# First layer of a twelve-stage sequence model: order of the first loads, statistics in two parts, Pool's work in pieces

### What is the reference?

```python
def _rmsnorm(x, g):
    return x * jax.lax.rsqrt(jnp.mean(x * x, axis=-1, keepdims=True) + EPS_RMS) * g

def _gla(h, Wq, Wk, Wv, Wg, Wo):
    q = _l2norm((h @ Wq).reshape(B, T, N_HEADS, D_K))
    k = _l2norm((h @ Wk).reshape(B, T, N_HEADS, D_K))
    v = (h @ Wv).reshape(B, T, N_HEADS, D_V)
    alpha = jax.nn.sigmoid(h @ Wg).reshape(B, T, N_HEADS, D_K)

    def step(S, inp):
        a_t, k_t, v_t, q_t = inp
        S = a_t[..., None] * S + k_t[..., None] * v_t[..., None, :]
        o_t = jnp.einsum('bhkv,bhk->bhv', S, q_t)
        return (S, o_t)
    ...
    return o @ Wo
```

### What does the change do?

The first loads are issued in another order: eight tiles of x, the key and query weights, a group of small ones (norm weight, two constants, Wo), the gate and value weights, the other 24 tiles of x; each part has its own semaphore. The other weights and constants move to the loads issued in `gla`. Statistics and norm factors of the first eight tiles are made ahead of the steps, those of the others by VectorE within the first round of steps, with Pool's two powers after sequences 0 and 1. The norm weight multiplies in ScalarE's copy of the transposed tokens, in place of the four scalings of weights. Four of VectorE's five memsets go to Pool. Pool scales queries and subtracts gates in eight pieces each, and TensorE waits for a piece of each in every step.

```diff
+EARLY = 8
...
-            for dst, src in g.first:
-                sp.dma_start(dst, src).then_inc(g.loaded, 16)
+            sp.dma_start(xs[:, 0:EARLY, :], g.x_in[:, 0:EARLY, :]).then_inc(g.x_loaded[0], 16)
+            for kind in "kq":
+                sp.dma_start(*g.w_loads[kind]).then_inc(g.w_loaded[kind], 16)
+            for dst, src in g.small_loads:
+                sp.dma_start(dst, src).then_inc(g.small_loaded, 16)
+            for kind in "zv":
+                sp.dma_start(*g.w_loads[kind]).then_inc(g.w_loaded[kind], 16)
+            sp.dma_start(xs[:, EARLY:NTILE, :], g.x_in[:, EARLY:NTILE, :]).then_inc(g.x_loaded[1], 16)
...
-            dve.wait_ge(g.loaded, 16 * len(g.first))
-            for t in range(NTILE):
+            dve.wait_ge(g.x_loaded[0], 16)
+            for t in range(EARLY):
                 dve.bn_stats(st[:, t, :], g.x[:, t * P:(t + 1) * P]).then_inc(stats, 1)
...
+            if first(s) and c == 0:
+                pe.wait_ge(g.w_loaded[kind], 16)
...
-            act.activation(hT[k][:, :], PB[:, 0:256], ACT.Copy).then_inc(h_ready, 1)
+            if first(s):
+                act.wait_ge(g.small_loaded, 16 * len(g.small_loads))
+            act.activation(hT[k][:, :], PB[:, 0:256], ACT.Copy, scale=g.g_attn[:, 0:1]).then_inc(h_ready, 1)
         if kind == "z":
+            if c == 0 and not first(s):
+                act.wait_ge(lna_ready, at(s - 1, HP - 1))
...
+    def dve_statistics(dve, n):
+
+        tiles = range(EARLY + 4 * n, EARLY + 4 * n + 4)
+        if n == 0:
+            dve.wait_ge(g.x_loaded[1], 16)
+        for t in tiles:
+            dve.bn_stats(st[:, t, :], g.x[:, t * P:(t + 1) * P]).then_inc(stats, 1)
+        dve.wait_ge(stats, 4 * n + 4)
+        for t in tiles:
+            dve.bn_aggr(g.mv[:, 2 * t:2 * t + 2], st[:, t, :]).then_inc(aggr, 1)
...
+    def pool_norm_first(pool, part, turn):
+        pool.wait_ge(var_ready, turn + 1)
+        pool.tensor_tensor(g.rs[:, part], norm_t[:, part], g.neg_half[:, part], ALU.pow).then_inc(rs_ready, 1)
...
-            pe.wait_ge(qs_ready, s * 2 + 1)
-        if hp == 2:
-            pe.wait_ge(qs_ready, s * 2 + 2)
+        pe.wait_ge(qs_ready, at(s, hp))
...
-        if hp == 0:
-            pe.wait_ge(lna_ready, s + 1)
+        pe.wait_ge(lna_ready, at(s, hp))
+        if first(s) and hp == 0:
+            pe.wait_ge(cleared, 1)
...
+        if first(s) and hp < 2:
+            dve.wait_ge(zeroed, 2 * hp + 2)
...
+        if s is None and 1 <= step <= 6:
+            dve_statistics(dve, step - 1)
+        if s is None and step == 7:
+            dve.wait_ge(aggr, NTILE - EARLY)
+            dve_norm_start(dve, late, 1)
+        if first(s) and step == 5:
+            dve_norm_second(dve, late, 1)
+        if isinstance(s, int) and s == 1 and step == 5:
+            dve_norm_end(dve, late, 1)
...
-            norm.vector(dve)
-            for w in (g.Wq, g.Wk, g.Wv, g.Wg):
-                dve.tensor_scalar(w[:, :], w[:, :], g.g_attn[:, 0:1], None, ALU.mult).then_inc(prep, 1)
-            dve.memset(SC, 0.0)
-            for b in R:
-                dve.memset(mid[b][:, 4 * P:6 * P], 0.0)
-                ins = dve.memset(sT[b][:, :, :].rearrange("p h c -> p (h c)"), 0.0)
-            ins.then_inc(zeroed, 1)
-            dve.wait_ge(zeroed, 1)
+            dve_norm_start(dve, early, 0)
+            dve.memset(SC, 0.0).then_inc(cleared, 1)
+            dve_norm_second(dve, early, 0)
+            dve_norm_end(dve, early, 0)
             in_steps(dve, dve_body, dve_end)
...
-            norm.gpsimd(pool)
+            pool_norm_first(pool, early, 0)
+            pool_norm_second(pool, early, 0)
+            for b in R:
+                pool.memset(mid[b][:, 4 * P:6 * P], 0.0).then_inc(zeroed, 1)
+                pool.memset(sT[b][:, :, :].rearrange("p h c -> p (h c)"), 0.0).then_inc(zeroed, 1)
...
-                for heads in (slice(0, 4), slice(4, HEADS)):
+                for hp in range(HP):
+                    rows = tok["q"][k][:, :, hp * P:(hp + 1) * P].rearrange("p t (h d) -> p t h d", d=DK)
+                    pool.tensor_tensor(rows, rows, rnq[:, :, 2 * hp:2 * hp + 2].unsqueeze(3).broadcast_to([P, 2, 2, DK]),
+                                       ALU.mult).then_inc(qs_ready, 1)
...
-                pool.tensor_tensor(lna[k], lna[k], az[:, :, :], ALU.subtract).then_inc(lna_ready, 1)
+                for hp in range(HP):
+                    ch = slice(hp * P, (hp + 1) * P)
+                    pool.tensor_tensor(lna[k][:, :, ch], lna[k][:, :, ch], az[:, :, ch], ALU.subtract).then_inc(lna_ready, 1)
...
+            sequence(0, 0)
+            pool_norm_first(pool, late, 1)
+            sequence(1, 1)
+            pool_norm_second(pool, late, 1)
+            with pool.Fori(0, NSEQ // 2 - 1) as i:
                 for k in R:
+                    sequence(i * 2 + (2 + k), k)
...
-            pe.wait_ge(prep, 4)
-            pe.wait_ge(zeroed, 1)
             in_steps(pe, pe_body, pe_end)
```

More of the change, by code:

```diff
@@ L134, in halves @@
     return ap.rearrange("p (a b) -> p a b", a=2)
+EARLY = 8
 def load(nc, g):
-    g.loaded = nc.alloc_semaphore("loaded")
+    g.x_loaded = [nc.alloc_semaphore(f"x_loaded{n}") for n in range(2)]
+    g.w_loaded = {kind: nc.alloc_semaphore(f"w_loaded_{kind}") for kind in "kqzv"}
+    g.small_loaded = nc.alloc_semaphore("small_loaded")
     sig = Signals(nc, "load")
     sb = Space(nc, "load")
-    st = sb("st", [P, NTILE, 6])
+    st = sb("st", [P, EARLY, 6])
     stats = sig("stats")
@@ L145, in load @@
     made = sig("made")
+    xs = g.x[:, :].rearrange("p (t d) -> p t d", d=P)
     with nc.Block() as block:
@@ L148, in _ @@
         def _(sp):
-            for dst, src in g.first:
-                sp.dma_start(dst, src).then_inc(g.loaded, 16)
+            sp.dma_start(xs[:, 0:EARLY, :], g.x_in[:, 0:EARLY, :]).then_inc(g.x_loaded[0], 16)
[6 more added lines that the diff above has]
+            sp.dma_start(xs[:, EARLY:NTILE, :], g.x_in[:, EARLY:NTILE, :]).then_inc(g.x_loaded[1], 16)
         @block.gpsimd
         def _(pool):
+            pool.memset(g.neg_half[:, :], -0.5)
             pool.memset(g.ident[:, :], 0.0).then_inc(made, 1)
-            pool.memset(g.neg_half[:, :], -0.5)
             pool.memset(g.ones[:, :], 1.0)
@@ L163, in _ @@
         def _(dve):
-            dve.wait_ge(g.loaded, 16 * len(g.first))
-            for t in range(NTILE):
+            dve.wait_ge(g.x_loaded[0], 16)
+            for t in range(EARLY):
                 dve.bn_stats(st[:, t, :], g.x[:, t * P:(t + 1) * P]).then_inc(stats, 1)
-            dve.wait_ge(stats, NTILE)
-            for t in range(NTILE):
+            dve.wait_ge(stats, EARLY)
+            for t in range(EARLY):
                 dve.bn_aggr(g.mv[:, 2 * t:2 * t + 2], st[:, t, :]).then_inc(aggr, 1)
@@ L251, in gla @@
     R = range(2)
-    norm = Norm(g, sb, sig, eps2=1e-6)
+    early, late = slice(0, EARLY), slice(EARLY, NTILE)
+    norm_t = sb("norm_t", [P, NTILE])
+    stats, aggr = sig("stats"), sig("aggr")
+    var_ready, rs_ready, var2_ready, rs2_ready, rs12_ready = (sig(n) for n in ("var", "rs", "var2", "rs2", "rs12"))
     hn = sb("hn", [P, 2, P])
@@ L267, in gla @@
     f64, f128 = [sb(f"f64{k}", [P, KQ, 2, 64]) for k in R], [sb(f"f128{k}", [P, KQ, P]) for k in R]
+    st = mid[1][:, 0:NTILE * 6].rearrange("p (t k) -> p t k", k=6)
     sT = [sb(f"sT{k}", [P, 2, 3 * P]) for k in R]
     oT = [sb(f"oT{k}", [P, HP, SEQ]) for k in R]
-    prep, zeroed, later_loaded = sig("prep"), sig("zeroed"), sig("loads")
+    cleared, zeroed, later_loaded = sig("cleared"), sig("zeroed"), sig("loads")
     names = ["hn", "hp", "h", "zp", "zm", "za", "ze", "zl", "lna", "kp", "qp", "sq", "ss", "bound", "rnk", "rnq", "vp", "v",
@@ L405, in dve_result, with dve_norm_start, dve_norm_second, dve_norm_end @@
         dve.tensor_tensor(g.y[:, seq_cols(s)], PB[:, 0:256], g.y[:, seq_cols(s)], ALU.add).then_inc(y_ready, 1)
+    var = g.mv[:, :].rearrange("p (t k) -> p t k", k=2)[:, :, 1]
+    def dve_statistics(dve, n):
[7 more added lines that the diff above has]
+            dve.bn_aggr(g.mv[:, 2 * t:2 * t + 2], st[:, t, :]).then_inc(aggr, 1)
+    def dve_norm_start(dve, part, turn):
+        dve.tensor_scalar(norm_t[:, part], var[:, part], LN_EPS, None, ALU.add).then_inc(var_ready, 1)
+    def dve_norm_second(dve, part, turn):
+        dve.wait_ge(rs_ready, turn + 1)
+        dve.tensor_tensor(norm_t[:, part], var[:, part], g.rs[:, part], ALU.mult).then_inc(var2_ready, 1)
+        dve.wait_ge(var2_ready, 3 * turn + 1)
+        dve.tensor_tensor(norm_t[:, part], norm_t[:, part], g.rs[:, part], ALU.mult).then_inc(var2_ready, 1)
+        dve.wait_ge(var2_ready, 3 * turn + 2)
+        dve.tensor_scalar(norm_t[:, part], norm_t[:, part], 1e-6, None, ALU.add).then_inc(var2_ready, 1)
+    def dve_norm_end(dve, part, turn):
+        dve.wait_ge(rs2_ready, turn + 1)
+        dve.tensor_tensor(g.rs12[:, part], g.rs2[:, part], g.rs[:, part], ALU.mult).then_inc(rs12_ready, 1)
```

(53 more changed lines are left out.)

### What does the profiler show before the change?

One profiled execution on the slowest core, in us unless ns is written; L12 is line 12 of the kernel. 1 busy time (PEld: TensorE's weight loads), 2 busy tenths in 40 slices (PEclk: granted clock), 3 DMA queues, 4 the chain that ended last, 5 costly groups with the idle time before them and its releaser, 6 DMA issues. The chain is left out here.

```text
span 2772.7 us, 47493 instructions
## 1 busy us (share of the span) xinstructions
PE 2133.4 (77%) x15968; PEld 1480.9 (53%) x15968; DVE 1794.6 (65%) x4213; ACT 1330.4 (48%) x2849; POOL 1220.9 (44%) x1099
## 2 busy tenths in 40 slices
PE   2799889898979688059299996859999999852780
PEld 0466566665668467047245554745556666541560
DVE  3678777777766756211467773848988889847113
ACT  2565646465634247023245554736666666620223
POOL 2453535344411000735422212557877778710663
PEclk9899999999999567579679998979999999965785
DMA  6400000000001000122333331000000000000113
GB/s 200 107 1 2 2 2 1 2 2 1 1 17 53 0 0 1 49 57 67 92 95 84 81 103 52 0 0 1 0 0 0 0 0 0 0 31 0 44 44 95
DMA packets 103467, 89.44 MB, mean 32 GB/s; under 512 B 12060, under 2 KB 90166, under 8 KB 103222
## 3 DMA queue, kind: packets, MB, share of 16 engines
q1 hardware_dynamic: 96150, 72.67, 9.5%
q0 software_dynamic: 7168, 14.73, 1.7%
HBM read 59.02 MB, written 40.96 MB: 36 GB/s over the span
## 5 line engine op out<-in xcount | busy, mean ns | idle before, releaser
L3264 POOL TENSOR_SCALAR mb_w<-mb_duT,mb_bT 128x256 f32<-128x256 f32 x512 | 467.9, 933 | 116.8 <-PE bank L3274 85.4
L3199 DVE TENSOR_TENSOR_SCAN mb_hs<-mb_dA,bank 128x512 f32<-128x512 f32 x256 | 301.0, 1206 | 34.6 <-issue 24.9
L3293 PE MATMUL bank<-mb_hc,ident 128*128 128x512 f32 x512 | 256.1, 624 | 15.7 <-DVE mb_hc L3209 15.4
L38 POOL TENSOR_TENSOR scrap<-ones 128x1 f32<-128x1 f32 x64 | 12.5, 195 | 575.4 <-DVE gla_ss L390 365.5
L3255 ACT ACTIVATE mb_dA<-mb_delta,mb_A 128x255 f32<-128x255 f32 x512 | 217.2, 498 | 8.4 <-DVE mb_hs L3199 8.2
L2421 DVE TENSOR_REDUCE ra_mx<-bank 128x2 f32<-128x512 f32 x256 | 163.9, 687 | 59.7 <-PE bank L2275 57.2
L2003 ACT ACTIVATE e_hid<-bank,e_b 128x512 f32<-128x512 f32 (+1 forms) x128 | 79.1, 635 | 256.0 <-PE bank L2047 178.0
L2511 ACT ACTIVATE ra_pT<-bank 128x512 f32<-128x512 f32 x256 | 141.2, 600 | 112.9 <-PE bank L2297 112.7
L3274 PE MATMUL bank<-ident,mb_w 128*128 128x128 f32 x1024 | 150.0, 280 | 34.4 <-DVE mb_hs L3199 26.3
L502 DVE TENSOR_TENSOR gla_mid<-bank,gla_ex 128x512 f32<-128x512 f32 x128 | 88.3, 690 | 128.4 <-ACT gla_ex L490 128.4
L518 DVE COPY_PREDICATED gla_sT<-c_seen,bank 128x768 f32<-128x768 int32 x128 | 130.1, 1017 | 36.5 <-issue 36.5
(11 more groups left out here) (538 smaller groups left out, 5684.4 us busy)
## 6 DMA issues: line engine op xcount, KB each, us to landing
results<-const_empty SPq DMA_DIRECT2D x2, 4096.0 KB
e_got<-results SPq DMA_DIRECT2D x32, 256.0 KB, 3.3
rope_rows<-ra_part SPq DMA_DIRECT2D x48, 128.0 KB, 1.9
ra_k<-rope_rows SPq DMA_DIRECT2D x32, 192.0 KB, 3.2
ra_q<-rope_rows SPq DMA_DIRECT2D x32, 192.0 KB, 4.3
queue<-const_spare_rows SPq DMA_DIRECT2D x1, 4128.0 KB
e_x<-queue SPq DMA_DIRECT2D x8, 516.0 KB
e_w<-in_L_ffn_w SPq DMA_DIRECT2D x2, 2048.0 KB, 8.1
```

The source lines that it names most:

```text
L3199: dve.tensor_tensor_scan(hs[n // 2 % 2][:, n % 2, :, :].rearrange("p c t -> p (c t)"), dA[n % RD][:, :, :].rearrange("p c t -> p (c t)"), ...
L3264: ins = pool.tensor_scalar(w[n % RH][:, h, :], duT[k][:, h, :], bT[k][:, h, n:n + 1], None, ALU.mult)
L3293: ins = pe.matmul(YB[:, :], g.ident[:, :], hc[grp % 2][:, j, :, :].rearrange("p c t -> p (c t)"), start=(n == 0), stop=(n == NS - 1))
```

### What were the times without the change?

| what | value |
|---|---|
| time, median of 3 runs (lowest, highest) | 2762.19 us (2758.3, 2762.64) |
| profiled execution: its own time, its span | 2774.5 us, 2772.7 us |
| busy share of the span: PE, PEld, DVE, ACT, POOL | 77, 53, 65, 48, 44% |
| 0 to 20 us: mean DMA rate | 277 GB/s |
| 0 to 40 us: PE busy | 0 us |
| 40 to 60 us: PE busy of 20 us | 6.84 us |
| 80 to 100 us: PE busy of 20 us, granted clock | 14.27 us, 0.72 |
| 300 to 400 us: PE, DVE, ACT, POOL busy of 100 us | 88.11, 77.60, 54.86, 43.63 us |
| 200 to 640 us: waits of POOL for key and query sums (`gla_ss`) | 213.8 us |
| 200 to 640 us: waits of PE or PEld for POOL | none listed |

### Faster or slower?

Run time went down by 2.7%.

The changed kernel takes 2684.97 us (2677.38 to 2691.93) against 2760.99 us of the kernel before, measured beside it: ratio 0.9725, interval 0.9697 to 0.9753, that is 76 us less. The predicted 2724 us and its range lie above it. The profiled execution has a span of 2683.4 us.

A forecast was written before the change was run, and what follows sets the result against it. The prediction saw TensorE idle to 52.7 us behind one chain at the first layer's start. Gains of 37.5 + 2.5 less 2 us of costs make 38, so 2762 - 38 = 2724 us, range 2714 to 2737.

The forecast's parts named there:

- The start, 37.5 us: First layer's head: TensorE's idle time before its first matmul shrinks from 52.7 to about 15 us, 37.5 us gained.
- The first x at about 6 us, and the norm weight in time: Start loads: eight tiles of x land near 6 us; the norm weight, by about 13 us, does not bind the copy.
- Statistics of the other tiles, 1 us: Remaining 24 tiles' statistics (6.4 us) fall into VectorE's pauses between ScalarE's chunks; 1 us allowed as cost.
- First sequence, 2.5 us from the first gate piece: First sequence: queries end about 1 us later, first gate piece some 3.8 us earlier than the whole subtraction; 2.5 us gained.
- Later sequences show no TensorE wait for Pool, so there pieces gain nothing: Sequences after the first: cutting Pool's work gains nothing; Pool's 2.5 us more per sequence go into its pauses.
- Extra waits of TensorE, about 1 us: All 128 steps: two added semaphore waits per step may cost 1 us in all.
- The way to a slower kernel, "Pool's longer work beside VectorE": Over 0.35 us lost in each of 128 steps, also to added waits: 45 us against 38, 2769 us; slower chance 0.03.

### Why was the prediction too slow by 39 us?

The main cause of what it missed: while Pool ran a long product or subtraction, VectorE's products with two SBUF operands stood still until it ended. Cutting Pool's work in pieces alone brought 2761.83 us down to 2726.14, 35.7 us; the prediction gave the pieces 2.5 us, in the first sequence alone.

- *The start, 37.5 us.* Right. It said that the chain before the first matmul would shrink from 52.7 to about 15 us; the trace shows 15.04. As a run by itself (new start, Pool's work uncut) it took 2726.22 us, 35.6 us less than before; taking it away from the whole change (Pool's pieces alone against all of the change) costs 41.2 us.
- *The first x at about 6 us, and the norm weight in time.* Right: the first tiles were there at 5.11 us, the loads that the copy waits for at 11.82, and ScalarE's copy let the projections start 1.25 us after the first transpose.
- *Statistics of the other tiles, 1 us.* Right in size: from the first matmul to the first gate matmul it is 29.6 us before and 27.7 after, 1.9 us less, where Pool's earlier first piece alone gives 2.5.
- *First sequence, 2.5 us from the first gate piece.* Right: TensorE's wait there fell from 6.45 to 3.97 us.
- *"Later sequences show no TensorE wait for Pool, so there pieces gain nothing."* This step failed. It looked for Pool's cost in the waits for Pool, and this cost is in none of them: it sits inside the durations of two VectorE products. In the trace before, each of them takes 0.42 us as a rule and up to 3.03 us beside a product or subtraction of Pool, ending 0.28 us behind it every time. Over thirteen steady sequences the two take 164.8 us before and 109.7 after, 55.1 us less (4.2 a sequence). VectorE's waits for ScalarE's exponentials rise from 95.9 to 119.7 us, and its other waits for TensorE's results fall by 2.7. That leaves 34.0 us, and the thirteen sequences became 33.9 us shorter, 2.6 each.
- *What the same step overlooked on TensorE.* Its waits for VectorE to take gate and value projections out of PSUM were there to be read before, 37.1 us in these sequences; after the change they are 4.0 (3.9 with the pieces alone, 37.3 with the new start but uncut work), while its waits for the first product of a step rise from 4.9 to 20.0. With them the busy time of the same 5,852 matmuls fell from 551.17 to 535.92 us, at a mean granted clock of 0.97 of full speed before and 0.99 after, mostly its upper level in both. So of the 33.9 us nearly half, 15.3, is time in which TensorE was busy. With the pieces alone those matmuls took 541.42 us at 0.98, and with the new start but uncut work 550.90 at 0.97: it came with the pieces. That the shorter pauses raised the clock is not shown by a run of its own.
- *Extra waits of TensorE, about 1 us.* Nothing to be seen: with eight pieces but TensorE's old points of waiting the kernel took 2687.18 us, against 2684.97 with a wait in every step, which is less than the runs scatter.
- *The way to a slower kernel, "Pool's longer work beside VectorE".* It named the right neighbours with the wrong sign. Pool does work longer (8.5 to 10.9 us a sequence for the two jobs), but what counts for VectorE is the length of one instruction.

The waits for exponentials that came back stem from ScalarE's own chain: in the step with the 3.70 us wait, ScalarE's timeline after has no pause between the logarithm and the exponentials, with a table load of 1.28 us on either side.

```profile
337.92 1.28 ACT L391 ACT_TABLE_LOAD   x1
339.22 1.91 ACT L391 ACTIVATE gla_az<-gla_az 128x2048 f32<-128x2048 f32 x1
341.04 0.36 ACT L554 ACTIVATE gla_oT<-bank 128x256 f32<-128x256 f32 x1
341.42 1.28 ACT L548 ACT_TABLE_LOAD   x1
342.71 0.39 ACT L548 ACTIVATE gla_ex<-bank 128x264 f32<-128x264 f32 x1
```

Before, the same chain ran beside the product that was held for 2.98 us. So about 43% of the freed time (23.8 of 55.1 us) was given back there; that ScalarE's chain is what bounds the step now was read from the trace, and not tried.

### What carries over to other kernels?

Look at least, median and longest duration of an instruction, not only at its mean: an instruction of one size that takes 0.42 or 3.0 us is being held; the wait views do not name the holder, and show at most the engines that wait behind it. Where VectorE has operations with two SBUF inputs beside long Pool instructions, cut Pool's work into pieces about as short as those operations; in the changed kernel two pieces gained 3 us where eight gained 41, as every product in the stretch can be held by a piece of its own. The shorter hold was the gain: with eight pieces but TensorE waiting as late as before, the kernel lost only 2 us.

### What did the runs show of the hardware?

The hold goes with VectorE's kind of operands. Beside Pool's products and subtractions the product of a PSUM and an SBUF operand keeps its 0.69 us (30 times in the kernel before), and the predicated copy from PSUM its 1.00 to 1.02 us (29 times in the changed kernel). This is as the Trainium skill has it in SBUF — State Buffer, section Who interferes with whom: a VectorE instruction with two SBUF inputs contends with a GpSimd instruction that reads SBUF, and the loser blocks entirely. The trace agrees, with 3.02 us against 0.42.

Not every Pool instruction holds for its whole length. A power of 128x32 takes Pool 5.46 us (335.40 to 340.86 in the kernel before) and reads SBUF too, and the two products at 336.46 and 336.81 take 0.42 us each, as do all 60 that overlap such a power in that kernel. The section SBUF: two separate sides of the same page says that whichever of the two starts first gets the port pair that they share for its whole instruction; for the power the measurement differs, and decides.

Memsets moved to Pool may not be free either: the first two operations on tokens at 12.70 us take 1.77 us after the change, where they took 0.60 before, while Pool's four memsets run from 12.41 to 14.33 us. That would be 1.2 us of the new start. That the memsets are the cause is read from the timeline; no run shows the start without them.
